# First two experts' first products from plain loads of their whole w1, and more warming products in the waits of the middle

## The chip, the cores and the metric

The kernel runs on one core of one Trainium2 chip. The metric is the device time of one execution in microseconds (us). TensorE is called PE, its weight loads PEld, VectorE DVE, ScalarE ACT, GpSimd POOL and SyncE SP; SP and POOL issue the large transfers.

## The reference

Input x is 32 sequences of 64 steps and 256 channels. A conditioning step integrates it, and a mixture of 8 experts (the best 2 of each row, with a capacity) works on the result:

```python
rates = relu(x) * 0.001
c = cond[:, None, :] + cumsum(rates, axis=1)
fl = floor(c)
spikes = (fl - concatenate([floor(cond)[:, None, :], fl[:, :-1, :]], axis=1)) / 0.001
logits = spikes.reshape(2048, 256) @ router_w.T
probs = softmax(logits); top_v, top_i = top_k(probs, 2); top_v /= sum(top_v)
for k in range(2):                    # capacity C = 640 places an expert
    pos  = place of the row among those that chose the same expert
    keep = pos < C
    h = gelu(expert_in @ w1[e])       # w1: 8 x 256 x 1024, exact gelu
    y = h @ w2[e]                     # w2: 8 x 1024 x 256
    out += y[slot] * gate * keep
return x + out
```

A row of spikes is almost always zero: its channel reaches a whole number in few steps only. A row without a spike adds nothing.

## The kernel before, in words

**Start (to about 16 us).** x comes in 8 groups of 256 rows (L388). For each, PE forms the running sums (L543 to L551), ACT or DVE turn them into floors, and PE weighs these into one number for each sequence and channel (L562).

**Middle (about 16 to 30 us).** From these numbers short steps on DVE, ACT and PE, each waiting for the one before, make a list of the rows that spike. They fill at most 256 slots (two tiles of 128). Then come the spikes of each slot (`spikes`, L1008 and L853), their turned form (L610), the router's logits (L621), the choice of two experts, ranks (L630), `routed` (L1037), and the places of each slot among its expert's *events* and *pairs* (L638 to L649, results `event_at` and `ev_info[..., 2]`). In the waits PE multiplies all-ones matrices that nobody reads: `keep_warm(n)` at L530 makes n products of 128x512; `WARM_MID` and `WARM` say how many at each place.

**An event** is one spike: a row of w1 for a channel. The experts are taken in four pairs d = 0 to 3 (experts 2d and 2d+1). For each d, DVE writes 0/1 matrices (`make_lanes`, L1048), PE multiplies them with what is known of each event (`make_map`, L662), DVE copies the result and computes the row numbers (`make_index`, L1053 and L1054), and POOL gathers the up to 128 rows of w1 that the events need into `w1_got[:, d]` (L501, a row is 4 KB). DVE also writes `ev_pair` (L1058), which says which event belongs to which pair of slot and expert. ACT clears each part of `w1_got` first (L794).

**Hidden and output.** `hidden(d)` (L687) is 8 products f32, the gathered rows as 128x128 weights and `ev_pair` as 128 columns; the trace shows two passes for each f32 product. ACT applies gelu to half of it at a time (L846). `project(d)` (L703) multiplies with w2 of both experts, 16 products of 256 columns that write to the two halves of the partitions. `take_pairs` (L674) fetches gates and slot numbers. `combine(d)` (L719, L720, L713) adds the results into rows of the output. PE's order is written out by hand at L726 to L738.

**Transfers.** SP issues, in this order: x, w2 of experts 0 to 4, then it waits until all four gathers of w1 have landed (L390 to L392), w2 of experts 5 to 7, and last the copy of x to the output (L396, 2 MB, semaphore `copied`). POOL issues the gathers, then two gathers of the x rows that get an expert's result. At the end it waits for `copied` and for each of the two sums that DVE makes (L1158, `out_set`) and scatters them over the copied output (L520).

Kernel text in full for what the change touches:

Of the kernel before, what the change touches and what calls it, by code (L numbers as in the profile page):

```python
# [9 lines left out]
I32 = mybir.dt.int32  # L10
# [5 lines left out]
P = 128  # L16
# [9 lines left out]
def adaln_ffn_kernel(nc, x, cond, router_w, w1, w2, out):  # L26
# [22 lines left out]
    WARM_START = 8  # L49
    WARM = (3, 3, 3, 3)  # L50
    WARM_MID = (2, 2, 2, 1, 1, 2)
    XG = TILES // 2
# [10 lines left out]
    with ExitStack() as ctx:  # L63
        def sb(name, shape, dt=F32):
            return ctx.enter_context(nc.sbuf_tensor(name, shape, dt))
# [4 lines left out]
        def sem(name):  # L70
            return ctx.enter_context(nc.semaphore(name))
# [98 lines left out]
        spare_theta = spare_sb[:, :, :].rearrange("p j c -> p (j c)")  # L170
        ev_pair = sb("ev_pair", [P, D, PAIRS])
        map_got = sb("map_got", [P, D, MI])
        pair_map = sb("pair_map", [P, ST, E, HALF], BF16)
        w1_index = sb("w1_index", [P, D], I32)
        w1_got = sb("w1_got", [P, D, FFN])
        w2_sb = sb("w2_sb", [P, E, FC, H])

        hT = spare_theta[:, 0:2 * FC * PAIRS].rearrange(
            "p (d f n) -> p d f n", d=2, f=FC)
        y = rate[:, 0, :, :]  # L180
        y_hi = sb("y_hi", [PAIRS, 2, H], F32R)
# [129 lines left out]
        paired = sem("paired")  # L311
        w1_in = [sem(f"w1_in{i}") for i in range(D)]
        h_ready = sem("h_ready")
# [50 lines left out]
        verdict_ps = bank[6][0:1, 0:1]  # L364
        MAP = [bank[i][:, 0:MI] for i in (0, 1, 6, 7)]
        OUT = [bank[t][:, 0:H] for t in range(ST)]
# [17 lines left out]
        @block.sync  # L384
        def _(sp):
            sp.dma_start(cond3[0:B, :], cond).then_inc(small_in, 16)
            for g in range(XG):
                sp.dma_start(x_sb[:, 2 * g:2 * g + 2, :], x_tiles[:, 2 * g:2 * g + 2, :]).then_inc(x_in[g], 16)  # L388
            for e in range(E):
                if e == E - 3:  # L390
                    for d in range(D):
                        sp.wait_ge(w1_in[d], 16)  # L392
                sp.dma_start(w2_sb[:, e, :, :], w2[e].rearrange("(f p) c -> p f c", p=P)).then_inc(w2_in[e], 16)
            for g in range(XG):
                sp.wait_ge(x_in[g], 16)
            sp.dma_start(out_tiles, x_sb[:, :, :]).then_inc(copied, 16)  # L396
            sp.wait_ge(copied, 16)
            sp.wait_ge(verdict_set, 1)
            with sp.If(sp.value_load(verdict[0:1, 0:1]) != P * NV):
                sp.wait_ge(added, 16 * ST)  # L400
                with sp.Fori(0, TILES) as j:
                    sp.wait_ge(g_rates, j + 1)
                    sp.dma_start(g_x[:, :], x_tiles[:, bass.ds(j, 1), :].rearrange("p a c -> p (a c)")).then_inc(gx_in, 16)
                with sp.Fori(0, E // 2) as pair:
                    for side in range(2):
                        e = pair * 2 + side

# [120 lines left out]
        def _(pe):  # L528
# [124 lines left out]
            def make_map(d):  # L653

                n = 0
                if d == 0:
                    pe.wait_ge(channels_set, 1)
                    pe.wait_ge(pairs_set, 1)
                for e in (2 * d, 2 * d + 1):
                    pe.wait_ge(maps_set, e + 1)  # L660
                    for t in range(ST):
                        mm = nc.tensor.matmul(MAP[d], ev_lane[:, t, e, :], ev_info[:, t, e, :],  # L662
                                              start=(n == 0), stop=(n == 2 * ST - 1))
                        n += 1
                mm.then_inc(mapped, 1)

            def take_pairs():
                pe.wait_ge(info_set2, 1)
                pe.wait_ge(pairs_mapped, E)
                for d in range(D):  # L670
                    for side in range(2):
                        at = slice(side * HALF, (side + 1) * HALF)
                        for t in range(ST):
                            mm = nc.tensor.matmul(pair_ps[at, d, :], pair_map[:, t, 2 * d + side, :], pair_info[:, t, :, 2 * d + side],  # L674
                                                  start=(t == 0), stop=(t == ST - 1))
                mm.then_inc(pair_mm, 1)

            def hidden(d):

                pe.wait_ge(w1_in[d], 16)  # L680
                pe.wait_ge(map_out, d + 1)
                for half in range(2):
                    if d >= 2:
                        pe.wait_ge(h_done, 2 * (d - 2) + half + 1)
                    for i in range(CH):
                        f = half * CH + i
                        mm = nc.tensor.matmul(HID[d % 2][half][:, i * PAIRS:(i + 1) * PAIRS],  # L687
                                              w1_got[:, d, f * P:(f + 1) * P], ev_pair[:, d, :], start=True, stop=True)
                    mm.then_inc(h_ready, 1)

            def project(d):

                pe.wait_ge(map_out, D)
                if d >= 2:
# [27 lines left out]

            for d in range(D):
                make_map(d)
                keep_warm(WARM[d])
            hidden(0)  # L726
            project(0)
# [60 lines left out]
        def _(act):  # L788
# [8 lines left out]
            clear_got(0)  # L797
            act.wait_ge(masks, 5)
# [9 lines left out]
            def sign_floors(g):  # L808
                act.wait_ge(cums, g + 1)
                if g >= RING:  # L810
# [28 lines left out]
                                 bias=offset[B:2 * B, :]).then_inc(positions_set, 1)  # L839
            clear_got(1)  # L840
            def gelu(d):
# [61 lines left out]
        def _(dve):  # L903
# [147 lines left out]
            def make_index(d):  # L1051
                dve.wait_ge(mapped, d + 1)
                link(v.tensor_copy(map_got[:, d, :], MAP[d]))  # L1053
                v.scalar_tensor_tensor(w1_index[:, d:d + 1], map_got[:, d, 0:1], 2 * d * H - 1 + FAR, map_got[:, d, 1:2],  # L1054
                                       ALU.add, ALU.add).then_inc(indexed, 1)

            def pair_events(d):
                v.tensor_scalar(ev_pair[:, d, :], slot1[:, 0:PAIRS], map_got[:, d, 2:3], None, ALU.is_equal).then_inc(map_out, 1)  # L1058

# [213 lines left out]
```

## Time and profile before

| | |
|---|---|
| median of 3 runs | 64.11 us (64.12, 64.11, 63.72) |
| profiled execution, its own time | 63.59 us |
| its span, first to last instruction | 61.9 us |
| busy share PE, PEld, DVE, ACT, POOL | 83%, 49%, 58%, 45%, 31% |
| mean granted clock of PE, share of full | 0.934 |
| moved by transfers | 14.82 MB |

The page of the profile splits the span in 40 slices of 1.55 us:

```profile
PE   3999999999556889977599999999999999992000
PEclk9999999999998555599999999999999999999995
DMA  0499999999999997004687723999999999400120
GB/s 0 95 368 305 358 336 340 360 348 350 331 350 348 349 348 246 1 5 106 132 313 265 262 99 68 297 365 301 364 351 350 387 383 387 147 5 0 58 91 11
```

Each digit is a share in tenths of a slice. PE is the share in which PE is busy, PEclk the granted clock, DMA the share of the 16 transfer engines. The line GB/s gives what they moved in each slice. The transfers have three phases: x and five w2 to the 16th slice, the gathers from the 19th, three w2 and the copy from the 26th to the 35th. What follows the 37th is the scatter of the result.

### The profile page before, as it was taken

Reading aid. Unit: us, or ns where it says so; the run is one execution under the profiler, and the core shown is the slowest. Engines: PE = TensorE matmul, PEld = TensorE weight load, DVE = VectorE, ACT = ScalarE, POOL = GpSimd, SP = SyncE. Lnnn points to the kernel's source line nnn. Section 1 sums busy time; section 2 is a strip of 40 time slices with the busy share of each in tenths; the row PEclk is TensorE's granted clock in tenths of the full one; section 3 lists DMA queues with packets and bytes.
Section 4 is the critical chain, followed back from the end, with each engine's and each line's share of the span. In section 5 each row is a group of like instructions: output and inputs, shape, how many; then the busy total and the mean of one; then the engine's idle time right before and its main releaser. Section 6 shows DMA issues by size and latency. Waiting matters only on the chain.

```text
span 61.9 us, 1164 instructions
## 1 busy us (share of the span) xinstructions
PE 51.1 (83%) x376; PEld 30.3 (49%) x376; DVE 35.6 (58%) x158; ACT 27.6 (45%) x46; POOL 19.3 (31%) x59
## 2 busy tenths in 40 slices
PE   3999999999556889977599999999999999992000
PEld 1324465644222433324296689966796656570000
DVE  3399998993677876799889439480320034036000
ACT  0499829965355879064033004830299920000000
POOL 6799993600002350075678400000000000001830
PEclk9999999999998555599999999999999999999995
DMA  0499999999999997004687723999999999400120
GB/s 0 95 368 305 358 336 340 360 348 350 331 350 348 349 348 246 1 5 106 132 313 265 262 99 68 297 365 301 364 351 350 387 383 387 147 5 0 58 91 11
DMA packets 13546, 14.82 MB, mean 239 GB/s; under 512 B 649, under 2 KB 13041, under 8 KB 13537
## 3 DMA queue, kind: packets, MB, share of 16 engines
q1 hardware_dynamic: 12608, 12.62, 63.0%
q0 software_dynamic: 816, 2.01, 10.0%
q10 hardware_dynamic: 112, 0.07, 0.8%
q8 instruction: 5, 0.08, 0.5%
q14 instruction: 5, 0.03, 0.1%
HBM read 13.08 MB, written 2.36 MB: 250 GB/s over the span
## 4 chain that ended last, share of the span: by engine, by line
PE 66%; DVE 9%; DMA 7%; issue 6%; POOL 4%; ACT 4%; POOLq 0%; DVEq 0%; ACTq 0%
PE bank L703 23%; PE bank L687 12%; PE bank L532 11%; DMA w_got<-in_L_ffn_w_dram,w_index 7%; PE bank L546 3%; POOL out_dram L520 3%; PE bank L551 3%; PE bank L543 3%; PE bank L562 2%; PE bank L719 2%; DVE floors L956 1%; PE bank L720 1%; ACT limit L860 1%; PE bank L713 1%; DVE x_lo L947 1%
## 5 line engine op out<-in xcount | busy, mean ns | idle before, releaser
L532 PE MATMUL bank<-ones_b 128*128 128x512 bf16 x37 | 13.9, 503 | 1.1 <-POOL ones_b L420 1.1
L703 PE MATMUL bank<-w_sb,spare_sb 128*64 128x256 f32 x128 | 14.7, 382 | 0.0
L703 PEld LDWEIGHTS bank<-w_sb,spare_sb 128*64 128x64 f32 x128 | 8.8, 137 | 4.5
L520 POOL DMA_INDIRECT out_dram<-floors,out_index x2 | 2.0, 1018 | 22.6 <-DVE floors L1158 22.3
L846 ACT ACTIVATE spare_sb<-bank 128x512 f32<-128x512 f32 x8 | 4.6, 592 | 8.4 <-PE bank L687 8.4
L687 PE MATMUL bank<-ev_pair,w_got 128*128 128x128 f32 x64 | 7.8, 278 | 0.6 <-DMA w_got<-in_L_ffn_w_dram,w_index 0.6
L687 PEld LDWEIGHTS bank<-ev_pair,w_got 128*128 128x128 f32 x64 | 7.4, 192 | 1.1 <-DMA w_got<-in_L_ffn_w_dram,w_index 1.1
L1065 DVE TENSOR_SCALAR rate<-bank,pair_gate 128x256 f32<-128x256 f32 x4 | 1.9, 484 | 9.5 <-PE bank L703 9.5
L501 POOL DMA_INDIRECT w_got<-in_L_ffn_w_dram,w_index x4 | 4.1, 1023 | 5.5 <-DVE w_index L1054 4.9
L532 PEld LDWEIGHTS bank<-ones_b 128*128 128x128 bf16 x37 | 3.5, 113 | 4.6 <-issue 2.9
L947 DVE SCALAR_TENSOR_TENSOR x_lo<-x_sb,x_hi 128x512 fp32r<-128x512 f32 x8 | 5.4, 686 | 0.1
L805 ACT ACTIVATE x_hi<-x_sb 128x512 fp32r<-128x512 f32 x8 | 4.7, 622 | 0.3 <-DMA x_sb<-in_x_dram 0.3
L794 ACT COPY w_got<-zero 128x1024 f32<-128x1024 f32 x4 | 4.1, 1038 | 0.0
L543 PE MATMUL bank<-x_hi,cum_r 128*128 128x512 f32 x8 | 3.9, 492 | 0.0
L812 ACT ACTIVATE floors<-bank,above 128x512 bf16<-128x512 f32 x4 | 2.7, 687 | 2.2 <-PE bank L551 2.1
L878 ACT ACTIVATE x_over<-x_sb,x_bound 128x4096 bf16<-128x4096 f32 x1 | 3.7, 3705 | 0.0
L956 DVE TENSOR_SCALAR floors<-bank 128x512 bf16<-128x512 f32 x4 | 2.8, 692 | 1.4 <-PE bank L551 1.2
L546 PE MATMUL bank<-x_lo,cum_r 128*128 128x512 f32 x8 | 3.4, 420 | 0.1
L873 ACT CAST y_hi<-rate 128x256 fp32r<-128x256 f32 x3 | 1.2, 402 | 4.6 <-DVE rate L1065 4.6
L551 PE MATMUL bank<-theta,spread 96*128 96x256 bf16 x16 | 3.2, 279 | 0.0
L1048 DVE TENSOR_SCALAR ev_lane<-slot,event_at 128x128 bf16<-128x128 bf16 x16 | 3.1, 246 | 0.0
L662 PEld LDWEIGHTS bank<-ev_info,ev_lane 128*128 128x128 bf16 x16 | 1.1, 105 | 3.0 <-DVE ev_lane L1048 1.7
(217 smaller groups left out, 77.6 us busy)
## 6 DMA issues: line engine op xcount, KB each, us to landing
w_sb<-in_L_ffn_w_dram SPq DMA_DIRECT2D x8, 1024.0 KB, 10.4
x_sb<-in_x_dram SPq DMA_DIRECT2D x8, 256.0 KB, 4.5
out_dram<-x_sb SPq DMA_DIRECT2D x1, 2048.0 KB, 14.9
cond<-in_cond_dram ACTq DMA_DIRECT2D x2, 32.0 KB, 2.1
w_got<-in_L_ffn_w_dram,w_index POOLq DMA_INDIRECT x4, 5.1
cond<-in_cond_dram SPq DMA_DIRECT2D x1, 32.0 KB, 2.0
x_rows<-in_x_dram,out_index POOLq DMA_INDIRECT x2, 3.8
out_dram<-floors,out_index POOLq DMA_INDIRECT x2, 2.9
```

The source lines that it names most:

```text
L501: g.indirect_dma_start(out=w1_got[:, d, :], out_offset=None, in_=w1_rows[:, :], in_offset=bass.IndirectOffsetOnAxis(ap=w1_index[:, d:d + 1 ...
L520: g.indirect_dma_start(out=out_rows[:, :], out_offset=bass.IndirectOffsetOnAxis(ap=out_index[:, t:t + 1], axis=0), in_=ffn_out[:, t, :], i ...
L532: nc.tensor.matmul(bank[2][:, 0:4 * P], ones_b[:, :], ones_b[:, :].unsqueeze(1).to_broadcast([P, 4, P]), start=True, stop=True)
L543: nc.tensor.matmul(CUM[g % 4][:, 0:GW], cum_r[:, :], x_hi[:, g % RING, :, :].rearrange("p j c -> p (j c)"), start=True, stop=False)
L546: nc.tensor.matmul(CUM[g % 4][:, 0:GW], cum_r[:, :], x_lo[:, g % RING, :, :].rearrange("p j c -> p (j c)"), start=False, stop=False)
L551: mm = nc.tensor.matmul(CUM[g % 4][:, i * H:(i + 1) * H], spread[:, BPT * j:BPT * (j + 1), :].rearrange("k b t -> k (b t)"), theta3[:, :], ...
L687: mm = nc.tensor.matmul(HID[d % 2][half][:, i * PAIRS:(i + 1) * PAIRS], w1_got[:, d, f * P:(f + 1) * P], ev_pair[:, d, :], start=True, sto ...
L703: mm = nc.tensor.matmul(Y[d % 2][at, :], hT[:, d % 2, f, at], w2_sb[:, 2 * d + side, f, :], start=(f == 0), stop=(f == FC - 1))
L794: nc.scalar.copy(w1_got[:, d, :], zero1[:, 0:1].to_broadcast([P, FFN])).then_inc(cleared, 1)
L805: nc.scalar.activation(x_hi[:, g % RING, :, :].rearrange("p j c -> p (j c)"), x_sb[:, 2 * g:2 * g + 2, :].rearrange("p j c -> p (j c)"), A ...
L846: nc.scalar.activation(hT[:, d % 2, half * CH:(half + 1) * CH, :].rearrange("p f n -> p (f n)"), HID[d % 2][half][:, 0:CH * PAIRS], ACT.Ge ...
L947: v.scalar_tensor_tensor(x_lo[:, g % RING, :, :].rearrange("p j c -> p (j c)"), x_sb[:, 2 * g:2 * g + 2, :].rearrange("p j c -> p (j c)"), ...
```

## The change

The first two experts no longer take part in events. Their whole w1 (4 loads of 128 rows, 512 KB each) is loaded by SP behind x and ahead of w2. The sum over all 256 channels is taken instead of the sum over the events: DVE writes `pair_map` of experts 0 and 1 earlier (now scaled by a 0/1 column), PE multiplies `spikes` with it (`place_steps`, 4 products bf16), ACT copies the result (`pair_steps`), and `whole_hidden(half, side)` makes 8 products f32 of 64 columns for each of the four combinations. These four calls stand in PE's order with `make_map` of d = 1, 2, 3 between them. The map, the index, the clearing and the gather of d = 0 are gone, and so are the 12 warming products behind the maps (`WARM`). `WARM_MID` goes from 2, 2, 2, 1, 1, 2 to 3, 6, 3, 3, 2, 3. SP issues w2 of experts 0 to 2 first, waits for the gathers of d = 1 and d = 2, and then issues w2 of experts 3 to 7 and the copy.

```diff
-    WARM = (3, 3, 3, 3)
-    WARM_MID = (2, 2, 2, 1, 1, 2)
+    FIRST_W2 = 3
+    HELD_FOR = 2
+    WARM_MID = (3, 6, 3, 3, 2, 3)
...
+            for e in range(2):
+                for k in range(KC):
+                    sp.dma_start(w1_whole[e][k], w1[e, k * P:(k + 1) * P, :]).then_inc(w1_whole_in[e], 16)
             for e in range(E):
-                if e == E - 3:
-                    for d in range(D):
+                if e == FIRST_W2:
+                    for d in range(HELD_FOR):
                         sp.wait_ge(w1_in[d], 16)
                 sp.dma_start(w2_sb[:, e, :, :], w2[e].rearrange("(f p) c -> p f c", p=P)).then_inc(w2_in[e], 16)
...
             def gather(d):
-                pool.wait_ge(cleared, d + 1)
-                pool.wait_ge(indexed, d + 1)
+                pool.wait_ge(cleared, d)
+                pool.wait_ge(indexed, d)
                 g.indirect_dma_start(
                     out=w1_got[:, d, :], out_offset=None, in_=w1_rows[:, :],
-                    in_offset=bass.IndirectOffsetOnAxis(ap=w1_index[:, d:d + 1], axis=0),
-                    bounds_check=E * H - 1, oob_is_err=False, compute_op=ALU.bypass).then_inc(w1_in[d], 16)
-
-            for d in range(D):
+                    in_offset=bass.IndirectOffsetOnAxis(ap=w1_index[:, d - 1:d], axis=0),
+                    bounds_check=E * H - 1, oob_is_err=False, compute_op=ALU.bypass).then_inc(w1_in[d - 1], 16)
+
+            for d in range(1, D):
...
+            def place_steps():
+
+                pe.wait_ge(lead_paired, 2)
+                for k in range(KC):
+                    for t in range(ST):
+                        mm = nc.tensor.matmul(pair_steps_ps[:, k, :], spikes[:, t, k * P:(k + 1) * P],
+                                              pair_map[:, t, 0:2, :].rearrange("p e n -> p (e n)"),
+                                              start=(t == 0), stop=(t == ST - 1))
+                mm.then_inc(pair_steps_mm, 1)
+
+            def whole_hidden(half, side):
+
+                pe.wait_ge(w1_whole_in[side], 16 * KC)
+                pe.wait_ge(pair_steps_set, 1)
+                for i in range(CH):
+                    f = half * CH + i
+                    for k in range(KC):
+                        mm = nc.tensor.matmul(HID[0][half][:, i * PAIRS + side * HALF:i * PAIRS + (side + 1) * HALF],
+                                              w1_whole[side][k][:, f * P:(f + 1) * P],
+                                              pair_steps[:, k, side * HALF:(side + 1) * HALF],
+                                              start=(k == 0), stop=(k == KC - 1))
+                if side:
+                    mm.then_inc(h_ready, 1)
...
-                keep_warm(WARM[d])
-            hidden(0)
+            place_steps()
+            whole_hidden(0, 0)
+            make_map(1)
+            whole_hidden(0, 1)
+            make_map(2)
+            whole_hidden(1, 0)
+            make_map(3)
+            whole_hidden(1, 1)
             project(0)
             take_pairs()
             hidden(1)
...
+            act.wait_ge(pair_steps_mm, 1)
+            nc.scalar.copy(pair_steps[:, :, :], pair_steps_ps).then_inc(pair_steps_set, 1)
             clear_got(3)
...
+            dve.wait_ge(pairs_set, 1)
+            for e in range(2):
+                for t in range(ST):
+                    ins = v.tensor_scalar(pair_map[:, t, e, :], slot1[:, e * HALF:(e + 1) * HALF], ev_info[:, t, e, 2:3],
+                                          info[:, t, 1:2], ALU.is_equal, ALU.mult)
+                ins.then_inc(lead_paired, 1)
...
-            make_lanes(0)
-            make_lanes(1)
-            make_index(0)
             make_lanes(2)
             make_lanes(3)
...
-            pair_events(0)
...
-            for e in range(E):
+            for e in range(2, E):
```

In SP's order, with what each row waits for in brackets, `w_sb` is w2 in the chip's memory. Before:

```order
L386 DMA cond<-in_cond_dram 32x256
L388 DMA x_sb<-in_x_dram 128x2x256 x8
L393 DMA w_sb<-in_L_ffn_w_dram 128x8x256 x5
L393 DMA w_sb<-in_L_ffn_w_dram 128x8x256 [waits w1_in2,w1_in3,w1_in1,w1_in0]
L393 DMA w_sb<-in_L_ffn_w_dram 128x8x256 x2
L396 DMA out_dram<-x_sb 128x16x256 [waits x_in4,x_in5,x_in3,x_in6,x_in2,x_in7,x_in1,x_in0]
```

And now:

```order
L396 DMA cond<-in_cond_dram 32x256
L398 DMA x_sb<-in_x_dram 128x2x256 x8
L401 DMA w_got<-in_L_ffn_w_dram 128x1024
L401 DMA rate<-in_L_ffn_w_dram 128x1024
L401 DMA spare_sb<-in_L_ffn_w_dram 128x1024 x2
L406 DMA w_sb<-in_L_ffn_w_dram 128x8x256 x3
L406 DMA w_sb<-in_L_ffn_w_dram 128x8x256 [waits w1_in2,w1_in1]
L406 DMA w_sb<-in_L_ffn_w_dram 128x8x256 x4
L409 DMA out_dram<-x_sb 128x16x256 [waits x_in4,x_in5,x_in3,x_in6,x_in2,x_in7,x_in1,x_in0]
```

Four loads of w1 have come ahead of w2, three w2 instead of five go ahead of the wait, and five instead of three stand behind it; the wait is now for two gathers.

On PE, from the last place product of the middle to the first `project`, before (the rows with maps and warming products come four times in all):

```order
L649 MATMUL bank<-routed,lead_cum 128x8
L532 MATMUL bank<-ones_b 128x512 x2
L662 MATMUL bank<-ev_info,ev_lane 128x3 x4
L532 MATMUL bank<-ones_b 128x512 x3
...
L687 MATMUL bank<-ev_pair,w_got 128x128 x8
L703 MATMUL bank<-w_sb,spare_sb 64x256 x16
L674 MATMUL bank<-pair_info,pair_map 64x4 x16
```

And now (each call of `whole_hidden` is 8 products of L708; for expert 0 the rows with `w_got` and `rate` alternate four times):

```order
L662 MATMUL bank<-routed,lead_cum 128x8
L545 MATMUL bank<-ones_b 128x512 x3
L696 MATMUL bank<-pair_map,spikes 128x128 x4
L708 MATMUL bank<-pair_steps,w_got 128x64
L708 MATMUL bank<-pair_steps,rate 128x64
...
L675 MATMUL bank<-ev_info,ev_lane 128x3 x4
L708 MATMUL bank<-pair_steps,spare_sb 128x64 x8
...
L739 MATMUL bank<-w_sb,spare_sb 64x256 x16
L687 MATMUL bank<-pair_info,pair_map 64x4 x16
```

The 8 products `hidden(0)` of 128 columns have become 32 of 64 columns, with the maps of d = 1 to 3 between them, so the index of each gather is now computed behind 8, 16 or 24 of these.

## Rows read from the trace of the kernel before

**Rows 1.** Chain of waits in order of time, middle: start us, us, what.

```profile
24.08 0.03 PE bank L649
24.11 0.87 PE bank L532 x2
...
25.03 0.23 PE bank L662 x2
...
26.51 4.05 DMA w_got<-in_L_ffn_w_dram,w_index
```

**Rows 2.** Chain of waits, the end.

```profile
55.66 0.44 DVE floors L1158
...
58.33 1.01 POOL out_dram L520
```

**Rows 3.** Timeline of SP: start us, us, engine line op out<-in xcount.

```profile
36.96 2.77 SPq L393 DMA_DIRECT2D w_sb<-in_L_ffn_w_dram  x3
40.02 2.61 SPq L396 DMA_DIRECT2D out_dram<-x_sb  x1
```

**Rows 4.** Transfers issued at 36.96, 40.02, 28.47 and 31.08 us: KB, us to landing.

```profile
w_sb<-in_L_ffn_w_dram SPq DMA_DIRECT2D x1, 1024.0 KB, 5.5
...
out_dram<-x_sb SPq DMA_DIRECT2D x1, 2048.0 KB, 14.9
...
w_got<-in_L_ffn_w_dram,w_index POOLq DMA_INDIRECT x1, 4.4
...
w_got<-in_L_ffn_w_dram,w_index POOLq DMA_INDIRECT x1, 5.8
```

**Rows 5.** Windows: us, busy of PE, PEld, DVE, ACT, POOL, PEclk, DMA, GB/s.

```profile
7.00:24.00 17.00, 14.46 (x105) 7.22 (x104) 13.28 (x45) 11.26 (x24) 5.46 (x24) 0.87 1.09 346
...
28.00:36.90 8.90, 8.06 (x80) 5.68 (x81) 6.64 (x44) 1.75 (x4) 5.04 (x5) 1.00 0.63 205
...
38.30:47.60 9.30, 9.30 (x83) 7.23 (x82) 3.38 (x14) 5.26 (x6) 0.00 (x0) 1.00 1.03 332
47.60:53.30 5.70, 5.70 (x52) 3.74 (x50) 1.20 (x4) 2.31 (x5) 0.00 (x0) 1.00 1.06 374
```

**Rows 6.** Timeline of PE, the products with w1 and w2.

```profile
30.60 2.05 PE L687 MATMUL bank<-ev_pair,w_got 128*128 128x128 f32 x16 [0.64 <-DMA w_got<-in_L_ffn_w_dram,w_index]
32.58 3.67 PE L703 MATMUL bank<-w_sb,spare_sb 128*64 128x256 f32 x32
...
40.19 3.67 PE L703 MATMUL bank<-w_sb,spare_sb 128*64 128x256 f32 x32
...
50.53 3.67 PE L703 MATMUL bank<-w_sb,spare_sb 128*64 128x256 f32 x32
```

**Rows 7.** Lines by form: weight loads and one short product, xcount, busy us, mean ns.

```profile
L703 PEld LDWEIGHTS bank<-w_sb,spare_sb 128*64 128x64 f32 x128 | 8.8, 137 | 4.5
L687 PEld LDWEIGHTS bank<-ev_pair,w_got 128*128 128x128 f32 x64 | 7.4, 192 | 1.1 <-DMA w_got<-in_L_ffn_w_dram,w_index 1.1
...
L621 PE MATMUL bank<-router,spikesT 128*128 128x8 bf16 x12 | 0.6, 169 | 0.1
```

**Rows 8.** Timelines of PE and ACT in the middle.

```profile
20.48 0.89 PE L610 MATMUL bank<-ident_b,spikes 128*128 128x128 bf16 x4
...
21.41 0.37 ACT L857 CAST spikesT<-bank 128x256 bf16<-128x256 f32 x1
```

**Rows 9.** Timeline of DVE: places, the first step of the gates, pair matrices.

```profile
24.15 0.18 DVE L1043 TENSOR_TENSOR ev_info<-bank,routed 128x16 bf16<-128x16 f32 x1
...
29.89 0.15 DVE L1094 TENSOR_TENSOR top_sum<-expo 128x2 f32<-128x2 f32 x1
...
32.27 2.46 DVE L1114 TENSOR_SCALAR pair_map<-slot,ev_info 128x64 bf16<-128x64 bf16 x16
```

**Rows 10.** Windows around the fall of the granted clock, columns as in rows 5.

```profile
18.05:19.00 0.95, 0.00 (x0) 0.00 (x1) 0.92 (x5) 0.93 (x2) 0.37 (x1) 1.00 1.10 350
19.70:26.40 6.70, 6.08 (x49) 2.35 (x48) 5.15 (x30) 4.19 (x8) 1.38 (x3) 0.50 0.76 239
```

More of the change, by code:

```diff
@@ L170, in adaln_ffn_kernel @@
         spare_theta = spare_sb[:, :, :].rearrange("p j c -> p (j c)")
-        ev_pair = sb("ev_pair", [P, D, PAIRS])
-        map_got = sb("map_got", [P, D, MI])
+        ev_pair = sb("ev_pair", [P, D - 1, PAIRS])
+        map_got = sb("map_got", [P, D - 1, MI])
+        pair_steps = sb("pair_steps", [P, KC, PAIRS])
         pair_map = sb("pair_map", [P, ST, E, HALF], BF16)
-        w1_index = sb("w1_index", [P, D], I32)
+        w1_index = sb("w1_index", [P, D - 1], I32)
         w1_got = sb("w1_got", [P, D, FFN])
@@ L179, in adaln_ffn_kernel @@
             "p (d f n) -> p d f n", d=2, f=FC)
+        spare_w1 = spare_theta[:, 2 * FC * PAIRS:2 * FC * PAIRS + KC * FFN].rearrange("p (k f) -> p k f", k=KC)
+        w1_whole = [[w1_got[:, 0, :], rate[:, 2:RING, :, :].rearrange("p r a c -> p (r a c)")],
+                    [spare_w1[:, k, :] for k in range(KC)]]
         y = rate[:, 0, :, :]
@@ L311, in adaln_ffn_kernel @@
         paired = sem("paired")
-        w1_in = [sem(f"w1_in{i}") for i in range(D)]
+        w1_whole_in = [sem(f"w1_whole_in{i}") for i in range(2)]
+        w1_in = [sem(f"w1_in{i}") for i in range(1, D)]
+        lead_paired = sem("lead_paired")
+        pair_steps_mm = sem("pair_steps_mm")
+        pair_steps_set = sem("pair_steps_set")
         h_ready = sem("h_ready")
@@ L364, in adaln_ffn_kernel @@
         verdict_ps = bank[6][0:1, 0:1]
-        MAP = [bank[i][:, 0:MI] for i in (0, 1, 6, 7)]
+        MAP = [bank[i][:, 0:MI] for i in (1, 6, 7)]
+        pair_steps_ps = bank[3][:, 0:KC * PAIRS].rearrange("p (k n) -> p k n", k=KC)
         OUT = [bank[t][:, 0:H] for t in range(ST)]
@@ L655, in make_map @@
                 n = 0
-                if d == 0:
+                if d == 1:
                     pe.wait_ge(channels_set, 1)
@@ L659, in make_map @@
                 for e in (2 * d, 2 * d + 1):
-                    pe.wait_ge(maps_set, e + 1)
+                    pe.wait_ge(maps_set, e - 1)
                     for t in range(ST):
-                        mm = nc.tensor.matmul(MAP[d], ev_lane[:, t, e, :], ev_info[:, t, e, :],
+                        mm = nc.tensor.matmul(MAP[d - 1], ev_lane[:, t, e, :], ev_info[:, t, e, :],
                                               start=(n == 0), stop=(n == 2 * ST - 1))
@@ L668, in take_pairs @@
                 pe.wait_ge(info_set2, 1)
-                pe.wait_ge(pairs_mapped, E)
+                pe.wait_ge(pairs_mapped, E - 2)
                 for d in range(D):
@@ L676, in take_pairs @@
                 mm.then_inc(pair_mm, 1)
+            def place_steps():
[18 more added lines that the diff above has]
+                    mm.then_inc(h_ready, 1)
             def hidden(d):
-                pe.wait_ge(w1_in[d], 16)
-                pe.wait_ge(map_out, d + 1)
+                pe.wait_ge(w1_in[d - 1], 16)
+                pe.wait_ge(map_out, d)
                 for half in range(2):
@@ L687, in hidden @@
                         mm = nc.tensor.matmul(HID[d % 2][half][:, i * PAIRS:(i + 1) * PAIRS],
-                                              w1_got[:, d, f * P:(f + 1) * P], ev_pair[:, d, :], start=True, stop=True)
+                                              w1_got[:, d, f * P:(f + 1) * P], ev_pair[:, d - 1, :], start=True, stop=True)
                     mm.then_inc(h_ready, 1)
             def project(d):
-                pe.wait_ge(map_out, D)
+                pe.wait_ge(map_out, D - 1)
                 if d >= 2:
@@ L721, in combine @@
                                          start=False, stop=False).then_inc(combined, 1)
-            for d in range(D):
-                make_map(d)
-                keep_warm(WARM[d])
-            hidden(0)
+            place_steps()
[6 more added lines that the diff above has]
+            whole_hidden(1, 1)
             project(0)
@@ L796, in _ @@
             act.wait_ge(warm_set, 2)
-            clear_got(0)
+            clear_got(1)
             act.wait_ge(masks, 5)
@@ L839, in _ @@
                                  bias=offset[B:2 * B, :]).then_inc(positions_set, 1)
-            clear_got(1)
             def gelu(d):
@@ L1051, in make_index @@
             def make_index(d):
-                dve.wait_ge(mapped, d + 1)
-                link(v.tensor_copy(map_got[:, d, :], MAP[d]))
-                v.scalar_tensor_tensor(w1_index[:, d:d + 1], map_got[:, d, 0:1], 2 * d * H - 1 + FAR, map_got[:, d, 1:2],
+                dve.wait_ge(mapped, d)
+                link(v.tensor_copy(map_got[:, d - 1, :], MAP[d - 1]))
+                v.scalar_tensor_tensor(w1_index[:, d - 1:d], map_got[:, d - 1, 0:1], 2 * d * H - 1 + FAR, map_got[:, d - 1, 1:2],
                                        ALU.add, ALU.add).then_inc(indexed, 1)
             def pair_events(d):
-                v.tensor_scalar(ev_pair[:, d, :], slot1[:, 0:PAIRS], map_got[:, d, 2:3], None, ALU.is_equal).then_inc(map_out, 1)
+                v.tensor_scalar(ev_pair[:, d - 1, :], slot1[:, 0:PAIRS], map_got[:, d - 1, 2:3], None, ALU.is_equal).then_inc(map_out, 1)
             def take_y(d):
```

## The prediction

> **What bounds the kernel now.** I read the chain of waits first, then the timeline of PE, then SP's queue and the transfers. From 30.60 us on PE works without a gap through the products with w1 and w2 [rows 6]; nothing but PE's own work sets the time there. In front of it the chain runs from the last place product (24.11) over two warming products (0.87) and the first map (ends 25.26) to the first gather, issued at 26.51 and landed after 4.05 [rows 1]. So the first gather is on the path, and the change takes it off. Behind PE the chain is DVE's sum (ends 56.10), the two scatters and their landing, to the span's end at 61.9: 5.8 us [rows 2].
>
> A second chain runs beside this one and decides nothing now, but by a small margin. SP holds back three w2 and the copy of x until all gathers have landed, issues them from 36.96 [rows 3], and the copy, issued at 40.02, lands 14.9 later, at 54.9 [rows 3, 4]. The scatters wait for the copy too (`copied`) and start from the sum at 56.10. The copy has **1.2 us to spare**.
>
> **The change, part by part.**
>
> *The way to the first hidden products.* The places of the pairs are written at 24.15 + 0.18 = 24.33 [rows 9]. Four pair matrices follow: 16 take 2.46, so 0.154 each and 0.62 in all. The trace shows them without the second operation that they now have; DVE's time for so small a tile is mostly fixed, so I price it at nothing, at worst 0.1 each. `place_steps` is 4 products of 128 columns. The like four of L610 took 0.89 with a wait inside [rows 8]; the short ones of L621 take 0.05 each [rows 7]. Between 0.2 and 0.9 I take 0.5. ACT's copy of 256 columns from PE's banks is the 0.37 of L857 [rows 8]. With 0.04 for each of four hops between engines (24.11 to 24.15 in rows 1 and 9), `whole_hidden` starts at **26.0**. Its w1 is there: it is the third to fourth MB of a queue that moves 346 GB/s from 7 us on [rows 5], so landed before 16 us.
>
> *32 products in place of 8.* Each f32 product has two passes, each with its own weight load. In `hidden(0)` 16 passes take 1.98 (30.60 to 32.58) [rows 6], 0.124 each. The moving columns are now 64 and not 128, but the weights stay 128 wide. A load of 64 columns shows 137 ns and one of 128 shows 192 [rows 7]: 55 ns more for 64 columns, so about 110 for 128. So the weights alone ask for 0.110 a pass, and halving the columns gives hardly anything. I take 0.118. The lower bound is half of what it is now, 0.06 (if the columns set it); the bf16 passes of L621, at 0.05 [rows 7], are the nearest row below. The upper is 0.165, a load and half a product one after the other. A call of 16 passes is 1.9, and four calls are 7.6 where `hidden(0)` had 2.0. The maps between them are 4 short products each, 0.05 each [rows 7], 0.2.
>
> The Trainium skill, page "TensorE: Matmul & The Clock Gate", section "Part 3: Packing small matmuls — row/col tiling", says that weight loads overlap with running products only when they use other row groups. These use all 128 rows, so by that rule a pass costs load plus product. The rows speak against it: 16 passes of 0.110 load and as much product could then not fit in 1.98.
>
> *PE's start into `project(0)`.* 26.0 + 4 × 1.9 + 3 × 0.2 = 34.2, where it was 32.58 [rows 6]: **1.6 later**, though a gather less is waited for. Gelu of each half is covered, the first by the third and fourth call, the second by the first half of `project(0)`. The map of d = 3 ends near 32.3, and DVE's way from there through the gates to the pair matrices is now 4 matrices shorter but 2.4 us later: from top_sum (29.89) to the end of the matrices (34.73) [rows 9] it took 4.8, now 4.2, so from about 32.8 to 37.0. `take_pairs` comes at 34.2 + 3.6 = 37.8. Covered, by 0.8.
>
> *Gathers.* The index of d = 2 now stands behind two calls: map done at 26.0 + 1.9 + 0.2 + 1.9 + 0.2 = 30.2. From the end of the map to the issue was 25.26 to 26.51, 1.25 [rows 1], and to landing 4.4 (4.05 the fastest, 5.8 the slowest) [rows 1, 4]. It lands at 35.9. With 0.1 for SP **the held transfers go at 36.0**, only 1.0 earlier than now, although one wait fewer is in it. The transfer engines stand nearly still from 25 to 28 us and move 205 GB/s to 36.9 [rows 5]; from the first load to the hold they carry the same 7 MB as before (2 MB w1 for two w2).
>
> *The held transfers.* Now 5 MB w2 and 2 MB copy instead of 3 and 2. Issue to landing of the copy was 54.9 - 36.96 = 17.96 [rows 3, 4]. Two more w2 are 2.10 MB, at 346 GB/s [rows 5] 6.1 us: 24.0. The gather of d = 3, issued near 33.5, shares the engines for a moment: 0.2. The copy lands at 36.0 + 24.2 = **60.2**. The last w2 (expert 7) lands 5.5 + 4 × 3.03 = 17.6 after the hold, at 53.6. PE wants it for `project(3)` at 34.2 + (50.53 - 32.58) = 52.15 [rows 6], so PE stands there 1.4 us and its sum comes at 53.6 + (56.10 - 50.53) = 59.2. That is 1.0 before the copy. `project(1)` at 41.8 finds its w2 (36.0 + 5.5 = 41.5).
>
> *Warming products.* 8 more in the middle, 12 fewer behind. The granted clock falls to the lower level (1.2 GHz) from 19.62 to 26.44, after a stretch of 0.95 us in which PE executes nothing [rows 10]. Four products more stand in that gap. At the full clock all the added ones end before the wait behind them does, and cost nothing; the gain is small, since the middle waits for DVE and ACT: I count none. At the lower clock a product is 0.43 [rows 1], and three in front of the ranks and places delay by 0.7 net of the idle time there, the one before `place_steps` by 0.4: 1.1. I take the clock as held.
>
> **Sum.** The end moves from a start at 56.10 to one at 60.2: +4.1. Against the profiled execution (63.59, span 61.9) that is 67.7, span 66.0. The median of the runs was 0.5 above that execution and the lowest run 0.1; I add 0.1: **67.8**. About 1% is what a measurement of this kernel tells from no change.
>
> **Rivals.**
>
> 1. *The lower clock stays in the middle.* Everything from 22 us on is 1.1 later, the hold too: 68.9. For it: the short steps leave PE half idle even with more warming [rows 10]. Against: the empty stretch is filled. Chance 0.2.
> 2. *A pass costs load and product in turn* (the rule above, as a mechanism: 0.165 a pass, 2.6 a call). The hold ends 1.4 later: 69.2. Chance 0.06.
> 3. *Short passes*, 0.06: calls of 0.95. Map of d = 2 at 28.3, hold to 34.1, copy at 58.3: 65.9. PE would be in front of the old kernel by 2 us and get nothing of it. Chance 0.12, since no row shows such loads pass faster than 0.110.
> 4. *The transfers aren't the end.* If they move 7.3 MB in the time that the old end allows, PE's own delay is left: +1.6, 65.2. It needs the copy at 57.7, that is 7.34 MB in 57.7 - 36.0 - 3.0 (what is fixed in the 17.96 beside 5.24 MB at 349) = 18.7 us: 393 GB/s on end. The rows show 332 for w2 and 374 for the copy [rows 5]. Chance 0.07.
> 5. *Faster than before.* Short passes as in 3, with PE at `project(0)` by 30.4, 2.2 earlier, and transfers that keep up: copy by 53.9 from a hold to 34.1, 7.34 MB in 16.8 us, 437 GB/s: 61.4. It decides only above that rate; no stretch shows it. Chance 0.03. Between 3 and 5 there is a narrow case near no change, 0.02.
>
> **Numbers.** The forecast has 0.5. Its own bounds (gather 4.05 to 5.8, passes 0.110 to 0.124, `place_steps` 0.2 to 0.9) are 67.0 to 69.0. The range takes in rivals 1, 2 and 3: **65.8 to 69.2**. Slower by over 1%: 0.94 by the cases, 0.92 with room for what I have not seen; within 1% 0.04; faster 0.04.
>
> **What would show it.** In the new profile: SP's row of five held w2 starting near 36; DMA near full from there with no gap to about 58; POOL's scatter released by the copy and not by DVE; `whole_hidden` in calls near 1.9 with passes at 0.11 to 0.12; `project(3)` waiting for w2. If POOL's scatter still follows DVE's sum, step "held transfers" is wrong. If the calls take about 1 us, the weight price is wrong. If PEclk still shows 5 between 20 and 26 us, rival 1 holds.

## The result and the profile after

The changed kernel takes 72.09 us (median of 10 runs, 69.41 to 74.08), the kernel before beside it 64.08 (63.45 to 64.62). It is **slower**, and by more than the forecast of 67.8 with its range of 65.8 to 69.2. The ten times fall in two parts: five lie between 73.06 and 74.08 at a mean granted clock of 0.85 to 0.86, five between 69.41 and 71.11 at 0.875 to 0.991. The ratio of 1.0935 (95% interval 1.0856 to 1.1014) takes the fastest of them alone, those from 69.41 to 70.19. The kernel before shows no such split (63.45 to 64.82 in all runs of it here). So there are two things to explain: why the better executions need 70, and why the others need 73.

The profiled execution is of the second kind (73.04 us, span 71.3). From its page, the granted clock and the transfers in 40 slices of 1.78 us:

```profile
PEclk9999999999999995555555556999999999999955
GB/s 0 191 328 324 366 410 409 396 346 347 348 348 339 43 0 0 0 5 152 133 145 67 130 399 354 344 350 347 348 349 350 347 381 382 354 59 0 0 109 29
```

In its chain of waits (start us, us, what) L708 is `whole_hidden`, L739 `project`, L1201 DVE's last sum:

```profile
25.41 0.41 PE bank L696 x4
...
26.36 3.12 PE bank L708 x16
...
29.57 3.52 PE bank L708 x16
...
33.17 3.51 PE bank L708 x16
...
36.77 3.52 PE bank L708 x16
40.28 5.46 PE bank L739 x32
...
49.74 3.60 PE bank L739 x32
...
65.15 0.43 DVE floors L1201
```

The first call takes 3.1 us, the others 3.5 each, and `project(0)` 5.5, where the next `project` takes 3.6. PE has no wait from 26.36 to its last product. Windows of the same trace (columns as in rows 5) show why:

```profile
26.40:26.90 0.50, 0.50 (x5) 0.50 (x6) 0.46 (x3) 0.50 (x1) 0.00 (x0) 1.00 0.00 0
27.00:29.00 2.00, 2.00 (x11) 2.00 (x11) 0.00 (x0) 1.75 (x4) 0.00 (x0) 0.50 0.00 0
...
26.95:40.20 13.25, 13.25 (x73) 13.14 (x72) 5.30 (x35) 2.40 (x5) 3.97 (x4) 0.50 0.27 73
40.30:44.00 3.70, 3.70 (x18) 2.11 (x20) 1.33 (x10) 0.60 (x1) 1.05 (x2) 0.50 0.99 354
```

The granted clock, at its upper level through the whole middle, falls to 1.2 GHz at 26.9, half a microsecond after `whole_hidden` has begun, and stays there for 17 us, although PE is busy all the time. The sum starts at 65.15 where it started at 55.66 [rows 2], 9.5 later, and that is the whole difference of the profiled times (73.04 - 63.59 = 9.45). `project(0)` starts 7.6 later in the chain (40.28, where the chain of before has 32.65 and its timeline 32.58 [rows 6]) and takes 1.9 more; from there on nothing differs.

### The profile page after: what moved, and what is told of

Its sections match the earlier page's. It is cut to its first block, busy times and chain, and to the rows that moved or that the text cites. A ratio compares the mean times of both kernels' runs of the same rounds, so it can differ in the third digit from the quotient of the medians.

```text
span 71.3 us, 1252 instructions
## 1 busy us (share of the span) xinstructions
PE 61.9 (87%) x422; PEld 42.2 (59%) x422; DVE 34.9 (49%) x151; ACT 26.7 (38%) x46; POOL 18.6 (26%) x58
## 4 chain that ended last, share of the span: by engine, by line
PE 78%; DVE 10%; issue 4%; POOL 3%; ACT 1%; POOLq 0%; DVEq 0%
PE bank L739 23%; PE bank L708 19%; PE bank L545 10%; PE bank L723 8%; PE bank L559 3%; POOL out_dram L533 3%; PE bank L564 2%; PE bank L556 2%; PE bank L575 2%; PE bank L755 2%; DVE pair_map L1088 1%; DVE floors L997 1%; PE bank L756 1%; PE bank L749 1%; DVE x_lo L988 1%
## 5 line engine op out<-in xcount | busy, mean ns | idle before, releaser
L739 PE MATMUL bank<-w_sb,spare_sb 128*64 128x256 f32 x128 | 16.6, 417 | 0.0
L739 PEld LDWEIGHTS bank<-w_sb,spare_sb 128*64 128x64 f32 x128 | 9.7, 151 | 5.6 <-issue 1.5
L545 PE MATMUL bank<-ones_b 128*128 128x512 bf16 x35 | 11.3, 462 | 1.1 <-POOL ones_b L433 1.1
L708 PE MATMUL bank<-pair_steps,spare_sb 128*128 128x64 f32 x32 | 7.3, 423 | 0.0
L708 PEld LDWEIGHTS bank<-pair_steps,spare_sb 128*128 128x128 f32 x32 | 7.0, 330 | 0.0
L723 PE MATMUL bank<-ev_pair,w_got 128*128 128x128 f32 x48 | 5.8, 277 | 0.0
L723 PEld LDWEIGHTS bank<-ev_pair,w_got 128*128 128x128 f32 x48 | 5.5, 192 | 0.0
L708 PE MATMUL bank<-pair_steps,w_got 128*128 128x64 f32 x16 | 4.8, 398 | 0.6 <-ACT pair_steps L903 0.6
L708 PE MATMUL bank<-pair_steps,rate 128*128 128x64 f32 x16 | 4.8, 403 | 0.0
L708 PEld LDWEIGHTS bank<-pair_steps,w_got 128*128 128x128 f32 x16 | 3.9, 300 | 0.7 <-issue 0.7
L708 PEld LDWEIGHTS bank<-pair_steps,rate 128*128 128x128 f32 x16 | 4.1, 315 | 0.0
```

The source lines that it names most:

```text
L545: nc.tensor.matmul(bank[2][:, 0:4 * P], ones_b[:, :], ones_b[:, :].unsqueeze(1).to_broadcast([P, 4, P]), start=True, stop=True)
L708: mm = nc.tensor.matmul(HID[0][half][:, i * PAIRS + side * HALF:i * PAIRS + (side + 1) * HALF], w1_whole[side][k][:, f * P:(f + 1) * P], p ...
L739: mm = nc.tensor.matmul(Y[d % 2][at, :], hT[:, d % 2, f, at], w2_sb[:, 2 * d + side, f, :], start=(f == 0), stop=(f == FC - 1))
```

## The experiments

**Theory 1:** the fall of the clock in `whole_hidden` makes PE late, and it falls because these products have 64 moving columns beside weights of 128. **Theory 2**, the forecast: the held w2 and the copy set the end. The rival for both is that PE's extra products alone do it, whatever the clock. Where nothing else is said, a kernel is timed against the one before on the same chip.

### The changed kernel again

> The changed kernel once more, for a profile at whatever clock it gets. Theory 1 (the clock, then PE): the granted clock falls while whole_hidden runs, its passes go from 0.118 to 0.22 us, and PE sets the end; executions in which the clock holds longer end earlier, at 68 to 70 us. Theory 2 (transfers): the five held w2 and the copy set the end even where the clock holds, with the copy landing after DVE's sum; then the scatter follows the copy, at a span of 66 to 68.

Four runs, 68.88 to 73.43. The profile caught the one at 68.88 (span 67.2, clock 0.969), an execution in which the clock holds through `whole_hidden`. Its timeline of PE (start us, us, engine line op, idle before):

```profile
28.23 1.98 PE L708 MATMUL bank<-pair_steps,spare_sb 128*128 128x64 f32 x16
30.05 0.24 PE L675 MATMUL bank<-ev_info,ev_lane 128*128 128x3 bf16 x4
...
33.98 3.67 PE L739 MATMUL bank<-w_sb,spare_sb 128*64 128x256 f32 x32
...
41.59 0.65 PE L739 MATMUL bank<-w_sb,spare_sb 128*64 128x256 f32 x2
43.96 1.30 PE L739 MATMUL bank<-w_sb,spare_sb 128*64 128x256 f32 x10 [1.73 <-DMA w_sb<-in_L_ffn_w_dram]
...
54.27 0.65 PE L739 MATMUL bank<-w_sb,spare_sb 128*64 128x256 f32 x2
55.91 3.67 PE L739 MATMUL bank<-w_sb,spare_sb 128*64 128x256 f32 x30 [0.99 <-DMA w_sb<-in_L_ffn_w_dram]
```

And its chain of waits:

```profile
26.32 1.97 PE bank L708 x16
...
31.55 5.63 DMA w_got<-in_L_ffn_w_dram,w_index
...
43.91 11.95 DMA w_sb<-in_L_ffn_w_dram
...
61.02 0.43 DVE floors L1201
```

A call is 1.82 here (28.23 to 30.05). PE reaches `project(0)` at 33.98, and then waits twice for a w2 of the held five. The chain goes through the gather of d = 2, SP's hold and the last w2. The copy (issued at 47.14, 14.0 to landing) lands at 61.1, DVE's first sum ends at 61.45: w2 decides, and the copy is only 0.3 ahead of it. So the transfers set the end of this execution, as theory 2 has it, and the clock that of the profiled one at 73.04.

In this execution the clock was low in the middle (22.0 to 25.4 us), and `whole_hidden` still starts at 26.32, against 26.36 in the trace in which it was high all through the middle.

### 128 moving columns

The edit in short, not line by line:

```diff
-  pair_steps[:, k, side*64:(side+1)*64]      -> 64 columns of HID
+  pair_steps[:, k, side, :]   # 128 columns, zeros for the other expert
+  # both experts' products are added up in the same 128 columns
```

> whole_hidden with 128 moving columns a product instead of 64: the other expert's 64 columns are zeros, both experts' products add up in one place, and weights, number of products and results stay the same. Theory 1: PE's columns now fill the time of a pass, the clock holds, a pass stays at 0.11 to 0.12, the four calls take 7.6 us in all and not 14; the kernel goes from 72 to 67 to 68.5 us, where the transfers bind. If columns and not weights set the pass at the full clock (a rival), it would be no slower than 0.11 a pass either, but then the 64-column passes seen at the full clock would have been 0.06, and 26.4 to 27 us of the changed kernel shows 0.118. Theory 2 alone (clock without weight): no change, 72.

70.25 us, four runs from 69.90 to 70.56, mean clock 0.962 to 0.977, ratio 1.0967 (1.0918 to 1.1017). Besides the columns the edit changes small things: POOL clears the tile, ACT copies it in two parts, the products come in another order, and `whole_hidden` starts 0.3 later (26.70). Weight loads and products of `whole_hidden` on one of its tiles, by form (mean ns behind the comma), first the changed kernel's profile at the lower clock:

```profile
L708 PEld LDWEIGHTS bank<-pair_steps,spare_sb 128*128 128x128 f32 x32 | 7.0, 330 | 0.0
...
L708 PE MATMUL bank<-pair_steps,spare_sb 128*128 128x64 f32 x32 | 7.3, 423 | 0.0
```

then the run again, at the upper one:

```profile
L708 PEld LDWEIGHTS bank<-pair_steps,spare_sb 128*128 128x128 f32 x32 | 3.7, 192 | 0.0
...
L708 PE MATMUL bank<-pair_steps,spare_sb 128*128 128x64 f32 x32 | 4.0, 277 | 0.0
```

and with 128 columns:

```profile
L712 PEld LDWEIGHTS bank<-pair_steps,spare_sb 128*128 128x128 f32 x32 | 4.2, 192 | 0.0
...
L712 PE MATMUL bank<-pair_steps,spare_sb 128*128 128x128 f32 x32 | 4.9, 275 | 0.0
```

At the upper clock 128 columns cost nearly what 64 cost: from the first call to `project(0)` PE takes 7.9 us (26.70 to 34.57) where it took 7.7 (26.32 to 33.98). And the clock does not fall: this is its line of the page of 128 columns.

```profile
PEclk9999999999999999999999999999999999999955
```

Theory 1 is borne out as far as this edit keeps the clock up; the small changes that came with the columns are not told apart from them. Its time of 67 to 68.5 was too low, by the same late w2 as above. From the chain of waits:

```profile
45.38 11.78 DMA w_sb<-in_L_ffn_w_dram
```

It lands at 57.16, 19.7 after the hold's end, and the sum ends at 62.75.

### The copy ahead of the hold

The lines that come in; they are taken out behind the last w2 (shortened):

```diff
                 if e == FIRST_W2:
+                    for g in range(XG): sp.wait_ge(x_in[g], 16)
+                    sp.dma_start(out_tiles, x_sb[:, :, :]).then_inc(copied, 16)
                     for d in range(HELD_FOR): ...
```

> The changed kernel with the copy of x to the output issued behind the first three w2, ahead of the wait for the gathers, when the transfer engines stand still. Theory 2: the copy is off the end; the fast executions go from 70 to about 68.5, and PE's late w2 decides. Theory 1: no change where the clock is low (73), since PE sets the end there.

Four runs, 72.05 to 73.73, all at a mean clock of 0.85 to 0.86. The copy was issued at 15.99 and landed 15.1 later, at 31.1, and the chain is that of the changed kernel:

```profile
29.56 3.52 PE bank L708 x16
...
40.27 5.40 PE bank L739 x32
...
65.06 0.44 DVE floors L1201
```

So at the lower clock the copy counts for nothing. What it is worth at the upper one this study doesn't show, since no run of the four was of that kind.

### The kernel before with the new transfers

Shortened:

```diff
+            for e in range(2):
+                for k in range(KC):
+                    sp.dma_start(whole[e][k], w1[e, k * P:(k + 1) * P, :])  # read by nobody
             for e in range(E):
-                if e == E - 3:
-                    for d in range(D): sp.wait_ge(w1_in[d], 16)
+                if e == 3:
+                    for d in range(3): sp.wait_ge(w1_in[d], 16)
```

> The kernel before with only the transfers of the change: four more loads of w1 (read by nobody) ahead of w2, three w2 in front of the hold, five behind it, the hold for three of the four gathers. Its products are those of before. Theory 2: the hold ends near 35.5, the copy lands near 35.5 + 24.2 = 59.7 and the scatter follows it: 67.2 us, 3.6 more than before. If the transfers are hidden: 64.

67.26 us (66.95 to 67.80), ratio 1.0546 (1.0488 to 1.0605), with the products of before. Its chain of waits:

```profile
29.52 5.13 DMA w_got<-in_L_ffn_w_dram,w_index
...
41.46 11.98 DMA w_sb<-in_L_ffn_w_dram
...
53.48 3.67 PE bank L710 x30
```

The forecast time was 67.2, and that it was met is in part luck: the hold ended at 34.7 and not near 35.5, and what the scatter waited for is again the last w2, landing at 53.44, 18.7 after the hold's end, and not the copy (landed at 58.7, forecast 59.7; DVE's sum ended at 59.03). **The schedule of the transfers alone costs 3.3 us.**

### Five w2 ahead of the hold

```diff
-    FIRST_W2 = 3
+    FIRST_W2 = 5
```

With 128 columns:

> 128 moving columns in whole_hidden (zeros beside each expert's 64), and five w2 instead of three ahead of the hold. Both of the costs found so far are off: the clock holds, and three w2 and the copy stand behind the hold as before the change. Left is PE's own delay: whole_hidden starts at 26.7, project(0) at 34.5 where it was 32.6, and from there PE's time to the last sum is the 23.5 us of before. Span 63.8, time 65.5. If anything else is in the loss, it is over 67.

65.43 us (65.00 to 65.84), ratio 1.0236 (1.0161 to 1.0311). Chain of waits:

```profile
28.62 1.89 PE bank L712 x16
...
34.46 3.60 PE bank L743 x32
...
57.47 0.43 DVE floors L1208
```

Both costs are off, and what is left is what was expected: `project(0)` starts at 34.46 for 32.65, and the sum at 57.47 for 55.66, 1.8 later both times.

With 64 columns, as changed:

> The changed kernel with five w2 ahead of the hold and nothing else. Transfers can't set the end now. The clock theory: two groups of executions, near 65.5 where the clock holds through whole_hidden and near 73 where it does not, with the mean clock at 0.86 in the second. If the low clock were only a sign of PE waiting for w2 late, there would be one group near 65.5.

72.79, 65.02, 73.16 and 70.99 us at mean clocks of 0.855, 0.976, 0.856 and 0.875. The one at 65.02 equals the kernel with 128 columns; the two at 73 equal the changed kernel, and the fourth lies between. The profile is of the one at 72.79:

```profile
PEclk9999999999999995555555557999999999999955
```

The rival of a single group is out: with no w2 late, the clock falls all the same and costs nearly 8 us (72.8 and 73.2 against 65.0; one execution of four had the clock up).

### Warming products

The change's numbers in the kernel before:

> The kernel before with only the change's numbers of warming products in the middle (3, 6, 3, 3, 2, 3). The three in front of the first map end after the map's matrices are there (0.64 at the full clock, 1.3 at the lower one, against 0.85 of DVE's work), so between 0.2 faster and 1 slower: 63.8 to 65; I expect 64.1.

63.95 us, ratio 0.9982 (0.9941 to 1.0023), mean clock 0.97 to 0.99 where the kernel before has 0.89 to 0.94. In the profile the clock no longer falls in the middle, and **nothing is gained**. With the last three numbers at 1:

> The kernel before with 3, 6, 3, 1, 1, 1: the long gap of PE at 18 us is filled, and nothing is added behind it. If the fall of the clock in the middle costs anything, this is 0.2 to 0.4 faster than before: 63.7. If the middle's steps on DVE and ACT hide it, no change.

63.74 us, ratio 0.9973 (0.9935 to 1.0011), mean clock 0.93 to 0.95. Here the clock still falls (22.5 to 29.3 us in the profile), so this run says little of a filled gap. No change that can be told in either; that fits a middle that waits for DVE and ACT at both levels. In the kernel with 128 columns and five w2 ahead, with before's numbers:

> The kernel with 128 moving columns in whole_hidden and five w2 ahead of the hold, but with the warming products of before in the middle (2, 2, 2, 1, 1, 2). Theory: the middle waits for DVE and ACT at either clock, and whole_hidden's passes are bound by weights: 65.4 as with the added ones if the clock is back before whole_hidden; up to 1.5 slower where the lower clock reaches into it, since a pass then takes 0.215.

67.73 us for 65.43. From its page and its chain of waits:

```profile
PEclk9999999999997555556999999999999999999996
```

```profile
27.07 3.75 PE bank L712 x16
...
30.91 1.89 PE bank L712 x16
```

Here the lower clock reaches into the first call, which takes 3.75 and not 2.0; 1.7 of the 2.3 us are that, and the rest is a start at 27.07 for 26.52. The expectation had allowed 1.5 at most. The same products that are worth nothing before are worth 2.3 us in front of `whole_hidden`.

### A part of it, beside the gather

PE's order, shortened; the warming products and the hold change too, as the text below says:

```diff
-            for d in range(D): make_map(d); keep_warm(WARM[d])
-            hidden(0)
+            make_map(0); keep_warm(4); place_steps()
+            whole_hidden(0); make_map(1); whole_hidden(1); make_map(2)   # 1/8 of hidden each
+            whole_hidden(2); make_map(3); hidden(0)                      # the other 5/8
```

> The kernel before, with the map and the gather of the first two experts kept, but three of their eight parts of hidden made from plain loads of w1 (384 columns of each, 0.75 MB in all) in the time in which PE waits for that gather; hidden(0) makes the other five. 128 moving columns with zeros, three gathers held for, the middle's warming products 3, 6, 3, 1, 1, 1. Theory: a pass costs 0.118 whatever its columns, so 24 passes of 2.8 us start at 27.6 and fit beside the gather; project(0) starts at 32.1 and not at 32.6. 0.4 us faster than before: 63.5. If DVE's four more matrices ahead of the other maps cost more than that, no change or slower.

66.38 us, ratio 1.0341 (1.0273 to 1.0409): a miss. The page of its profile and the chain's end:

```profile
PEclk9999999999999955555589999999999999999997
```

```profile
42.93 15.72 DMA out_dram<-x_sb
```

The clock was low from 22.5 to 32.8, over nearly all of the 24 passes (from 27.69 on), which made maps, indices and the hold's end late (37.85); the copy landed at 58.65 and set the end, 0.2 after DVE's sum, which was late as well (58.02 to 58.45).

> The same with two of eight parts from plain loads. project(0) starts near 32.3: 0.25 faster than before, 63.65.

66.51 us (64.96 to 68.06), ratio 1.0223 (1.0152 to 1.0293): a miss too, with mean clocks from 0.88 to 0.94. In its profile (67.28 us) the clock stays low from 22.6 to 36.3, through its 16 passes, the rest of `hidden(0)` and the start of `project(0)`, and PE sets the end. Windows, the first of `hybrid3` and the others of `hybrid2`:

```profile
27.70:32.70 5.00, 5.00 (x29) 4.88 (x30) 2.11 (x14) 2.38 (x4) 1.00 (x1) 0.50 0.21 62
27.70:32.70 5.00, 4.20 (x27) 4.02 (x27) 2.09 (x15) 2.47 (x4) 1.00 (x2) 0.50 0.21 62
32.80:36.20 3.40, 3.40 (x18) 2.99 (x19) 3.02 (x23) 1.06 (x2) 2.43 (x3) 0.50 0.77 213
```

Apart from the short maps these products have 128 moving columns or more. Where the clock is low already, 128 columns don't bring it back at once.

> Three of eight parts of the first hidden products from plain loads, as in hybrid3, but with warming products 3, 6, 3, 3, 2, 2 in the middle and a hold for two gathers. hybrid3 lost because the lower clock (22.5 to 32.8 us) doubled its 24 passes, and because its copy landed at 58.7. With the clock held the passes take 2.8 us, project(0) starts at 32.2 to 32.5, the copy lands before 54: 63.4 to 63.8, equal to before or 0.4 faster. If the clock falls all the same, 65 to 66.

63.67 us in 12 runs (63.11 to 64.19) beside 64.17 for the kernel before, ratio **0.9931 (0.9890 to 0.9972)**: 0.7% below the kernel before. A ratio of 1 lies outside the interval, but the gain is under the 1% that the prediction took for what a measurement tells, and the kernel before itself had a median of 63.89 in the 23 runs beside the two warming experiments above, on the same chip. So a small gain is likely and not shown. Timeline of PE:

```profile
30.53 0.61 PE L758 MATMUL bank<-pair_steps,spare_sb 128*128 128x128 f32 x4
30.98 0.24 PE L679 MATMUL bank<-ev_info,ev_lane 128*128 128x3 bf16 x4
31.42 1.38 PE L706 MATMUL bank<-ev_pair,w_got 128*128 128x128 f32 x10 [0.20 <-DMA w_got<-in_L_ffn_w_dram,w_index]
```

The passes end while the first gather is still on its way, and what is left of `hidden(0)` is 10 passes and not 16. The profiled execution had `project(0)` at 32.7, no earlier than before, since its first gather landed at 31.4 and not at 30.6; its span of 62.0 is above that of the faster runs (61.3 to 61.8). Where in those the gain stands, no profile shows. The two numbers that were changed together (warming and hold) are not told apart either.

## Why the prediction was wrong

**The step that failed** is "I take the clock as held". It was asked only of the middle, where it held in the profiled run, and never of `whole_hidden`, the one place with a new kind of product. The text had priced the passes as bound by weights and concluded that half the columns are worth hardly anything; whether the clock stays up beside such passes was not asked. Nor was a price at the lower clock given: a pass is 0.220 there (3.52 for 16), 1.9 times the 0.118 of the forecast. The four calls took 13.7 us and not 7.6, which is 6.1 more, and `project(0)` 1.9 more.

The rival on the lower clock was sized at 1.1, for warming products in the middle alone. The case came in the run at 68.88 (clock low from 22.0 to 25.4), and the 1.1 did not: `whole_hidden` started at 26.32, as with the clock up. That its 68.9 is the time of this run is luck. Its argument also misread rows 10: between 19.70 and 26.40 PE was busy for 6.08 of 6.70 us and not half idle.

**The pass price was right.** 0.118 forecast, 0.114 at the upper clock with 64 columns (1.82 for 16) and 0.118 with 128. The rival of short passes is out, and so is that of load and product in turn, by which a pass would be 0.165 and the columns would count in full. `project(0)` was forecast at 34.2 and began at 33.98 where the clock held; the start was 0.3 late, and passes and maps (0.1 each, not 0.2) took 0.5 less. The rule of the Trainium skill in "TensorE: Matmul & The Clock Gate", section "Part 3: Packing small matmuls — row/col tiling", on loads that overlap only with other row groups, does not hold for these full-height f32 passes.

**The pair matrices** were priced at nothing for their second operation. Four took 0.93 and not 0.62, within the bound given (0.1 each). `whole_hidden` started at 26.3, not 26.0.

**The held transfers** are the second step that failed, and by size: the executions of the changed kernel with a mean clock above 0.93 took 68.9 to 70.9, all above the forecast and only one within its range. That transfers behind the hold set the end was right for these, but each term was a little short. The gather of d = 2 took 5.6 to land, not 4.4. The first held w2 took 6.7 (37.25 to 43.9), not 5.5, beside the last gather, so `project(1)` did not find its w2 but waited 1.7. The last landed 18.6 after the hold's end (55.86), not 17.6, and held `project(3)`. The sum ended at 61.45 for 59.2, and the copy landed at 61.1 for 60.2. Span 67.2 for 66.0. The order of the two was the other way round: w2 decides, and the copy is 0.3 ahead of it. So the scatter still followed DVE's sum, which the prediction had named as the sign that this step is wrong. In the schedule alone, on the products of before, the forecast of 67.2 met 67.26, by the luck told above.

**Warming products** counted for nothing in the sum. That is right for the kernel before (0.9982) and wrong for the changed one, where 2.3 us hang on them.

Of the loss, then, the runs show three parts: PE's longer way, 1.5 us (65.43 for 63.89, everything else off); the transfers' schedule, which raises that to 70; and the lower clock, which makes 73 of it and then hides the transfers. The parts depend on each other: the schedule costs 3.3 us by itself and 4.8 beside the longer way (70.25 for 65.43), the lower clock 3 beside the late w2 and about 7.5 without them.

**What stays open.** Why the clock holds through 64-column passes in some executions and falls in others. In the one that held, the clock had been low just before (22.0 to 25.4); in the three profiles in which it fell it had not. There it fell at 26.9, 26.8 and 26.6, only 0.4 to 0.6 us after the first of these passes, and before them PE had stood twice for 0.55 to 0.57 us, much as it did with 128 columns (0.57 and 0.61), where the clock did not fall. So the runs show that the edit to 128 columns kept the clock up; they don't show by which of its changes, nor what sets off the fall.

## What to carry to other kernels

Price a product by its weight load where it has few columns, and then ask what the clock will do while it runs: here filling such products with zero columns cost 0.2 us. It was worth 3 us against the executions at 73, and about 7.5 once no w2 was late. When loads move ahead of a hold, add up the bytes behind it against the first work that needs them, one transfer at a time and not only the last. Warming products are worth what stands behind them and scales with the clock, not what they do to the mean clock.

## What the runs showed of the hardware

- The granted clock fell to 1.2 GHz and stayed there for 17 us while both PE and its weight loads were busy without a gap (26.95 to 40.20: 13.25 and 13.14 of 13.25). With 128 instead of 64 moving columns, half of them zeros, it held through these passes in both profiles, and the mean clock of all 8 executions (0.962 to 0.982) leaves room for little more than its fall behind the last product. With 64 columns 7 of 25 executions (13 of the changed kernel, 4 each of three runs) have a mean above 0.93, and the others 0.85 to 0.895.
- Where the clock was at the lower level when passes of 128 columns began, it stayed there for some time though PE was busy: 3.7 us with the warming products of before (27.07 to 30.8) and 5.1 in `hybrid3` (27.69 to 32.8). In `hybrid2` it stayed for 8.5 us (27.78 to 36.3), with one wait of PE of 0.72 us in it.
- A weight load of f32 follows the clock: 192 ns at the upper level and 330 at the lower, and a pass 0.114 to 0.118 and 0.220. At the upper level 64 moving columns took 0.114 and 128 took 0.118.
- The transfers moved 396 to 410 GB/s in the slices from 9 to 14 us, while the loads of w1 in rows of 4 KB were on their way, and about 348 in the next four, with w2 in rows of 1 KB.
